# Batches 3 to 8 in pairs: one pass of the shared up product for two batches

## The edit

The loop is gone. Batches 0 and 1 are done one by one (`single`), batches 2 to 7 in pairs (`pair(a, b)`). In a pair a tile of the shared up product is one block of hidden features for both batches: each matmul streams 512 columns past a block of Wi where two streamed 256 each. Then come a's shared down products, a's expert tiles and down products (the two chunks of rows take turns by groups of features), b's expert tiles, and b's four down products. The h of both batches of the next pair is made within a pair, after the shared tile 6 and after b's expert tile 2; batch 1 makes it for batches 2 and 3, after its tiles 3 and 7. `hT_split` and `h_keep` hold two batches.

```diff
-    TURN_T = {"first": 4, "middle": 2}
-    SPLIT_X, SPLIT_T = {"first": 4, "middle": 4}, {"first": 5, "middle": 4}
-    H_TILE = 6
+    TURN_T1, SPLIT_X1, SPLIT_T1 = 4, 4, 5
+    H_TILE, H_PAIR_TILE = 6, 2
+    SINGLES = 2
...
-        hT_split = sb("hT_split", [P, 2, DC, S], FP32R)
+        hT_split = sb("hT_split", [P, 2, 2, DC, S], FP32R)
...
+        def product_slot(b, net):
+
+            if is_single(b):
+                return net
+            return b % 2 if net == SHARED else 0
+
+        def product_of_net(slot, tt, part_):
+
+            return prod_split[:, slot, part_, tt * FPT:(tt + 1) * FPT, :]
+
+        def product_of_pair(f, part_):
+
+            return prod_split[:, :, part_, f, :]
+
...
-        def over_batches(eng, body):
-
-            body("first", 0)
-            with eng.Fori(1, B - 1) as b:
-                body("middle", b)
-            body("last", B - 1)
+        def over_batches(single, pair):
+
+            for b in range(SINGLES):
+                single(b)
+            for a in range(SINGLES, B, 2):
+                pair(a, a + 1)
...
+                    if b == 1:
+                        if t == 0:
+                            x_hi(2)
+                        if t == 1:
+                            T_hi(2)
+                            keep_h(1)
+                        if t == 4:
+                            keep_h(2)
+                        if t == 6:
+                            x_hi(3)
+                        if t == 7:
+                            T_hi(3)
...
+                softmax_exp(b)
+                copy_small(b, EXPERT, 1)
+                if b == 1:
+                    hT_hi(3)
+
+            def pair(a, b):
+                more = a + 2 < B
+                sets = pieces_before(a, None)
+                g0 = tiles_before(a)
+                for f in range(FC):
+                    for n, k in sets.get(f, ()):
+                        piece_hi(n, k)
+                    gelu(g0 + f)
+                    if f > 0:
+                        prod_hi(g0 + f - 1, product_of_pair(f - 1, HI))
+                    if f == 1:
...
+                    if f == 4 and more:
+                        x_hi(a + 2)
+                    if f == 5 and more:
+                        T_hi(a + 2)
+                prod_hi(g0 + FC - 1, product_of_pair(FC - 1, HI))
+                copy_small(a, SHARED, 0)
+                copy_small(a, SHARED, 1)
+                g0 = expert_tiles(a)
+                for t in range(TPN):
+                    if t >= HALF_TILES:
+                        piece_hi(b + 1, t - HALF_TILES)
+                    gelu(g0 + t)
+                    if t > 0:
+                        prod_hi(g0 + t - 1, product_of_net(0, t - 1, HI))
+                    if t == 1 and more:
+                        x_hi(b + 2)
+                    if t == 2 and more:
+                        T_hi(b + 2)
+                prod_hi(g0 + TPN - 1, product_of_net(0, TPN - 1, HI))
+                for k in WI_HALF1:
+                    piece_hi(b + 1, k)
+                if more:
+                    hT_hi(a + 2)
+                copy_small(a, EXPERT, 0)
+                warm_exp(a)
+                softmax_exp(a)
+                copy_small(a, EXPERT, 1)
+                g0 = expert_tiles(b)
+                for t in range(TPN):
+                    if t in (1, 2):
+                        piece_hi(b + 1, WO[t - 1])
+                    gelu(g0 + t)
+                    if t > 0:
+                        prod_hi(g0 + t - 1, product_of_net(0, t - 1, HI))
+                    if t == 2 and more:
+                        keep_h(a + 2)
+                prod_hi(g0 + TPN - 1, product_of_net(0, TPN - 1, HI))
+                copy_small(b, SHARED, 0)
+                if one_part(b, EXPERT):
+                    copy_row(b)
+                else:
+                    copy_small(b, EXPERT, 0)
+                if more:
+                    hT_hi(b + 2)
+                warm_exp(b)
...
+                softmax_exp(b)
+                if not one_part(b, EXPERT):
...
+                        T_lo(1)
+                    if b == 1:
+                        if t == 0:
+                            turn_T(2)
+                        if t == 1:
+                            x_lo(2)
+                            T_lo(2)
+                        if t == 6:
+                            turn_T(3)
+                            x_lo(3)
+                        if t == 7:
+                            T_lo(3)
+                net_lo(g0 + TILES - 1, EXPERT, TPN - 1)
+                for n, k in sets.get(TILES, ()):
+                    piece_lo(n, k)
+                if b == 0:
+                    turn_g0()
+                    dve.wait_ge(g0T_done, 1)
+                    dve.wait_ge(g1_landed, 16)
+                if b == 1:
+                    h_add(3)
+                    turn_h(3)
+                sum_parts(b, SHARED, 0)
+                gate_terms(b, SHARED)
+                hT_lo(b + 1)
+                sum_parts(b, EXPERT, 0)
+                gate_terms(b, EXPERT)
+                gate_logits(b)
+                gate_shift(b)
+                sum_parts(b, SHARED, 1)
+                gate_weights(b)
+                add_up(b)
+                if b == 1:
+                    hT_lo(3)
+
+            def pair(a, b):
+                more = a + 2 < B
+                sets = pieces_before(a, None)
+                g0 = tiles_before(a)
+                for f in range(FC):
+                    for n, k in sets.get(f, ()):
+                        piece_lo(n, k)
+                    if f == H_TILE + 1 and more:
+                        h_add(a + 2)
+                        turn_h(a + 2)
+                    product(g0 + f)
+                    if f > 0:
+                        pair_lo(g0 + f - 1, f - 1)
+                    if f == 4 and more:
+                        turn_T(a + 2)
+                    if f == 5 and more:
+                        x_lo(a + 2)
+                        T_lo(a + 2)
+                pair_lo(g0 + FC - 1, FC - 1)
+                sum_parts(a, SHARED, 0)
+                gate_terms(a, SHARED)
+                sum_parts(a, SHARED, 1)
+                g0 = expert_tiles(a)
+                for t in range(TPN):
+                    if t >= HALF_TILES:
+                        piece_lo(b + 1, t - HALF_TILES)
+                    product(g0 + t)
+                    if t > 0:
+                        net_lo(g0 + t - 1, 0, t - 1)
+                    if t == 1 and more:
+                        turn_T(b + 2)
+                        x_lo(b + 2)
+                    if t == 2 and more:
+                        T_lo(b + 2)
+                net_lo(g0 + TPN - 1, 0, TPN - 1)
+                for k in WI_HALF1:
+                    piece_lo(b + 1, k)
+                sum_parts(a, EXPERT, 0)
+                gate_terms(a, EXPERT)
+                gate_logits(a)
+                if more:
+                    hT_lo(a + 2)
+                gate_shift(a)
+                gate_weights(a)
+                add_up(a)
+                g0 = expert_tiles(b)
+                for t in range(TPN):
+                    if t in (1, 2):
+                        piece_lo(b + 1, WO[t - 1])
+                    if t == H_PAIR_TILE + 1 and more:
+                        h_add(b + 2)
+                        turn_h(b + 2)
+                    product(g0 + t)
+                    if t > 0:
+                        net_lo(g0 + t - 1, 0, t - 1)
+                net_lo(g0 + TPN - 1, 0, TPN - 1)
+                sum_parts(b, SHARED, 0)
+                gate_terms(b, SHARED)
+                if not one_part(b, EXPERT):
+                    sum_parts(b, EXPERT, 0)
+                gate_terms(b, EXPERT)
+                gate_logits(b)
+                if more:
+                    hT_lo(b + 2)
+                gate_shift(b)
+                sum_parts(b, SHARED, 1)
+                gate_weights(b)
+                add_up(b)
+
...
+            def banks_of_tile(g):
+
+                wait(pe, prod_done, g - 1)
+                return enumerate(((up_gate[g % 2], gate_ready), (up_lin[g % 2], lin_ready)))
...
+            def pair_tile(a, f):
+
+                for m, (bank, ready) in banks_of_tile(tiles_before(a) + f):
+                    terms = [(c, l, r) for c in range(DC) for l, r in PASSES]
+                    for i, (c, l, r) in enumerate(terms):
+                        last = nc.tensor.matmul(bank[:, :, :], wi_split[m][:, SHARED, l, c, f * P:(f + 1) * P],
+                                                hT_split[:, :, r, c, :], start=i == 0, stop=i == len(terms) - 1)
+                    last.then_inc(ready, 1)
...
+            def single(b):
+                if b > 0:
...
+                    net_tile(b, *divmod(t, TPN))
+                    if b == 0 and t == TURN_T1:
...
+                    if b == 0 and t == H_TILE:
+                        h_product(1)
+                    if b == 1 and t == 3:
+                        h_product(2)
```

(216 more changed lines are left out.)

247 lines of the change are left out of this document (102 added, 145 removed).

## What the kernel has to compute

```python
Tb = T[itok_B_1_98 - 1]                       # one 256x256 matrix for each batch
h = x + jnp.einsum('bij,bjk->bik', Tb, x)
def ffn(h, wi0, wi1, wo):                     # wi0, wi1: 256x1024, wo: 1024x256
    return (gelu(h @ wi0) * (h @ wi1)) @ wo
shared = ffn(h, sWi0, sWi1, sWo)
expert = ffn(h, Wi0[label], Wi1[label], Wo[label])
gate_in = concatenate([expert[:, 0], shared[:, 0]], axis=-1)
w = softmax(relu(gate_in @ g0) @ g1, axis=-1)
out = h + expert * w[:, 0] + shared * w[:, 1]
```

## The kernel as it stood

| what | before |
|---|---|
| time, median of 3 runs | 300.31 us |
| the profiled execution: its time, its span | 299.43 us, 297.5 us |
| TensorE (PE) busy; its weight loads (PEld) | 293.3 us (99%); 281.1 us (94%) |
| VectorE (DVE) busy; ScalarE (ACT) busy | 224.1 us (75%); 175.1 us (59%) |
| share of TensorE in the chain that ended last | 96% |
| all waits of TensorE on other engines | 1.4 us, in the first 9 us |
| VectorE, mean of one: product with the gelu; its low part | 0.688 us; 0.682 us |
| VectorE, mean of one: low part of a weight piece; of x | 1.214 us; 0.686 us |
| VectorE, turning one T | 0.70 us |
| ScalarE, loading a function table | 1.28 us |
| granted TensorE clock | 1.0 |

### Profiler output for the unedited kernel

How to read it: one execution, slowest core, us unless ns; L and a number is a source line. 1 busy time by engine, 2 the same in 40 slices (tenths; PEclk the granted TensorE clock), 3 DMA queues, 4 the chain that set the end, 5 groups by cost and what they waited for, 6 DMA issues and landing times.

```text
span 297.5 us, 6195 instructions
## 1 busy us (share of the span) xinstructions
PE 293.3 (99%) x2192; PEld 281.1 (94%) x2192; DVE 224.1 (75%) x433; ACT 175.1 (59%) x291; POOL 20.1 (7%) x38
## 2 busy tenths in 40 slices
PE   8999999999999999999999999999999999999996
PEld 7999989999899989999899998999989999899995
DVE  2899878995778947698478985699756996678745
ACT  4688636872487524974348834587346772487532
POOL 0004310000100001000110001100020000200010
PEclk9999999999999999999999999999999999999999
DMA  5998767763525443352633535244361552210001
GB/s 164 306 360 215 184 192 211 227 206 82 130 63 185 140 142 70 106 186 98 161 83 113 169 98 149 71 141 143 103 172 40 149 199 63 86 35 0 3 0 37
DMA packets 49456, 39.30 MB, mean 132 GB/s; under 512 B 17700, under 2 KB 41124, under 8 KB 49444
## 3 DMA queue, kind: packets, MB, share of 16 engines
q1 hardware_dynamic: 48772, 38.29, 43.3%
q0 software_dynamic: 256, 0.52, 0.8%
q10 hardware_dynamic: 416, 0.33, 0.4%
HBM read 34.93 MB, written 3.93 MB: 131 GB/s over the span
## 4 chain that ended last, share of the span: by engine, by line
PE 96%; DVE 1%; issue 1%; ACT 0%; POOL 0%; POOLq 0%; ACTq 0%; DVEq 0%
PE up_gate L794 31%; PE up_lin L794 31%; PE down L809 9%; PE down L810 5%; PE spare L809 4%; PE front L809 4%; PE front L757 3%; PE front L810 2%; PE spare L810 2%; PE up_lin L847 1%; PE down L871 0%; PE down L807 0%; PE down L806 0%; DVE net_sum L712 0%; DVE out_sb L726 0%
## 5 line engine op out<-in xcount | busy, mean ns | idle before, releaser
L794 PE MATMUL up_gate<-hT_split,wi_split 128*128 128x256 f32 x768 | 102.9, 283 | 0.2 <-ACT hT_split L556 0.2
L794 PE MATMUL up_lin<-hT_split,wi_split 128*128 128x256 f32 x768 | 102.6, 283 | 0.0
L794 PEld LDWEIGHTS up_gate<-hT_split,wi_split 128*128 128x128 f32 x768 | 96.8, 192 | 0.8 <-issue 0.4
L794 PEld LDWEIGHTS up_lin<-hT_split,wi_split 128*128 128x128 f32 x768 | 96.8, 192 | 0.0
L651 DVE TENSOR_TENSOR prod<-up_lin,prod 128x512 f32<-128x512 f32 x64 | 44.0, 688 | 29.1 <-PE up_lin L794 21.1
L512 ACT ACTIVATE prod<-up_gate 128x512 f32<-128x512 f32 x64 | 38.2, 597 | 43.8 <-PE up_gate L794 29.6
L500 ACT CAST prod_split<-prod 128x512 fp32r<-128x512 f32 x64 | 39.2, 613 | 9.6 <-DVE prod L651 9.6
L636 DVE TENSOR_TENSOR prod_split<-prod,prod_split 128x512 fp32r<-128x512 f32 x64 | 43.7, 682 | 0.7
L809 PE MATMUL down<-wo_split,prod_split 128*128 128x512 f32 x120 | 42.8, 399 | 0.0
L622 DVE TENSOR_TENSOR wi_split<-raw,wi_split 128x1024 fp32r<-128x1024 f32 x32 | 38.8, 1214 | 1.3 <-ACT wi_split L479 1.2
L810 PE MATMUL down<-wo_split,prod_split 128*128 128x256 f32 x128 | 36.0, 281 | 0.0
(11 more groups left out here) (86 smaller groups left out, 266.4 us busy)
## 6 DMA issues: line engine op xcount, KB each, us to landing
raw<-in_L_cond_Wi_dram SPq DMA_DIRECT2D x32, 512.0 KB, 4.2
raw<-in_L_cond_Wo_dram SPq DMA_DIRECT2D x16, 512.0 KB, 4.2
raw<-in_L_cond_sWi_dram SPq DMA_DIRECT2D x8, 256.0 KB, 6.1
out_dram<-out_sb SPq DMA_DIRECT2D x16, 128.0 KB, 1.7
x_sb<-in_x_dram SPq DMA_DIRECT2D x7, 256.0 KB, 2.9
h_spill<-h_blocks SPq DMA_DIRECT2D x28, 64.0 KB, 1.8
hT_blocks<-h_spill SPq DMA_DIRECT2D x7, 256.0 KB, 2.8
T_blocks<-in_L_cond_T_dram SPq DMA_DIRECT2D x48, 32.0 KB, 2.5
```

Of the source, the lines that this page charges most:

```text
L794: last = nc.tensor.matmul(bank[:, j, :], wi_split[m][:, net, l, c, f * P:(f + 1) * P], hT_split[:, r, c, :], start=i == 0, stop=i == len(t ...
```

## Measured

The edit cost 7.6% of the run time.

The changed kernel takes 323.56 us (median of six runs, 322.10 to 327.52) against 300.18 us for the kernel before: ratio 1.0757, 95% interval 1.0729 to 1.0785. One of the six runs, 327.52 us, counts as slow (mean granted TensorE clock 0.974, in the others 0.984 to 0.989) and is left out of the ratio. The profiled execution took 323.74 us, its span is 321.9 us; before it was 297.5 us, so the trace has 24.4 us to explain.

What follows compares the result with a forecast made beforehand. The prediction took TensorE, 99% busy, as the bound: 300.3 us less 1.4 for wider matmuls, plus waits of 4.8, 7.2, 5 and 4, gives 319.9, set to 318 for overlap, between 309 and 324 in 8 of 10 cases.

Steps and rivals of the forecast that it cites:

- TensorE is the bound: Whole kernel: TensorE is 99% busy, so the change pays where it removes TensorE time and costs where TensorE must wait.
- The wide stream gains 1.4 us: Three pairs: 288 matmuls of 512 columns replace 576 of 256, each saving 0.005 us, 1.4 us in all.
- way to 298 us: Other side: weight loads set the 256-column step, 512 columns need some 0.22 us, waits shrink; faster by over 0.5%: 0.05.
- a's shared down products wait for a low part: After a pair's shared tiles: tile 6's low part is made behind tile 7's product; 1.6 us, three times, 4.8.
- a's expert down products wait alike: After a's expert tiles: 8.6 us of VectorE against 5.8 of TensorE, 2.8 us twice, last pair 1.6; together 7.2.
- The gate's chain of a stands in front of b's first product: At b's third expert tile: the needed product comes behind a's gate chain, about 1.7 us, three times 5.
- Batch 1 waits twice for 2 us: Batch 1: batch 3's h right after tile 7, behind T's split, 2 us; its transposed split last on VectorE, 2 us.
- The sum is 319.9: Whole kernel: 300.3 - 1.4 + 4.8 + 7.2 + 5 + 4 = 319.9 us; some waits should overlap, so 318.

## Afterwards

### Why the prediction held, and which of its sizes were off

The change made the kernel slower, 323.56 us for 300.18, because TensorE, which had hardly waited before, now waits for VectorE at fourteen places: 21.3 us of idle time, and some 7 us more that come with it, against 3.8 us that its wider matmuls save. The proof is the kernel with all its work and its pairs, in which only the order of a few instructions was changed so that what TensorE waits for stands first: 299.93 us, with 1.5 us of those waits left.

The prediction was 318 us, between 309 and 324, slower with a chance of 0.92. Below, a and b are the first and the second batch of a pair, and a low part is the second of the two parts into which an fp32 operand is split, which VectorE makes. Step by step:

- *TensorE is the bound, so only its matmuls can gain and only its waits can lose.* This held: VectorE's and ScalarE's busy times hardly moved (225.0 us for 224.1, 175.6 for 175.1).
- *The wide stream gains 1.4 us.* The mechanism was right, the size was not. The step of a 512-column matmul was taken as the rest of a pair of 512 and 256 columns, 0.235 us; streamed back to back it is 0.227 (six in 1.36 us). With two streams of 256 columns put back the kernel took 327.13 us, so the gain is 3.6 us; the rows give 288 x 0.0133 = 3.8. The prediction's way to 298 us had the step at some 0.22 us, nearer than its own sum, but let the waits shrink to what the stream gains, and they were 21.3 us.
- *a's shared down products wait for a low part behind the last tile's product: 1.6 us, three times.* It was 1.45 each time in idle time, and 1.62 from the end of the last tile's stream to the first down product. With that low part ahead of the product there was no such wait.
- *a's expert down products wait alike, 2.8, 2.8 and 1.6 us.* They waited 2.16, 2.16 and 1.45. The work was added up by the mean time of an instruction, 0.68 us, but VectorE's like instructions follow each other by 0.60 us (114.83 to 115.44). With the low parts made first in both places the kernel took 314.46 us, 9.1 less.
- *The gate's chain of a stands in front of b's first product: 1.7 us, three times.* It was 1.81, 1.85 and 1.48. The chain stands there on two engines: in the first pair ScalarE's gelu, behind a's exponentials and a table load of 1.28 us, ended at 148.15, and VectorE began the product at 148.52. With that gelu and product ahead of the softmax, together with the other reorderings, this wait was gone from the pairs.
- *Batch 1 waits twice for 2 us, for batch 3's h and for its transposed copy.* No row stood behind these two figures, but the waits were 2.10 and 2.27. With another order in batch 1 alone the kernel took 318.94 us, 4.6 us less.
- *The sum is 319.9, and some of the waits should overlap, so 318.* This step failed: all eleven waits stand in the trace one after the other in TensorE's own order, 19.6 us of idle time for the 21 that were forecast. And three costs were left out, 8.5 us together. Emptying and filling TensorE adds some 0.26 us to each wait, 3.6 together. Behind two of the waits, of 2.27 and 2.16 us, the granted clock was 0.61 and 0.51 for a while, which cost 3.2 us. And three more waits make 1.7 us: two of 0.19 for the low part of T, and one of 1.32 in batch 1, for a product behind batch 0's sums. These began at 42.08 us where they had begun at 40.39, as VectorE had stood 2.80 us instead of 1.14 for a DMA ahead of them; why that transfer ended later isn't shown.
- *The range.* That 323.56 us lies inside it, 0.4 us below its upper end, is in part luck: the stream's gain was forecast 2.4 us too small and the waits 1.4 too large, which makes up for almost half of the 8.5 us that were left out.

The Trainium skill says, in "TensorE: Matmul & The Clock Gate", section "Architectural detail: the array is 16× 32×32, not 1× 128×128", that ScalarE and VectorE take their instructions strictly in order, while TensorE may only pull weight loads ahead. The trace of the changed kernel agrees: ScalarE stood idle for 3.20 us until its last gelu at 113.41, though the input of the high part behind it in line had been there since 111.95, and VectorE stood idle until its last product at 114.83, though the low part behind it, which TensorE needed next, had its input from 114.51.

The kernel with all the reorderings shows one thing more: the wide stream's 3.6 us do not make it faster than the kernel before (299.93 us for 300.18). In its first pair 71.38 us pass from the first tile to that of the next pair, where two batches took 71.58 before; of the 1.28 us that the stream gains there, 1.1 go in seven breaks of less than 0.4 us each, mostly at the changes from tiles to h and from tiles to down products. Whether these can be closed was not tried.

### What to carry to other kernels

Where one engine is busy for 99% of the span, the gain of a change like this is bounded by the few nanoseconds that it takes from each instruction (here 13 ns at 288 matmuls, 3.8 us), while each new direct dependence on another engine costs the latency of that engine's chain (here 1.3 to 2.3 us at twelve places). So ask of each place where the busy engine now takes up the product of its own last tile: which instructions make it (here on ScalarE and on VectorE), and what stands ahead of them in their engines' order. When such a wait shows in the profile, look at the order first: an instruction that waits for the newest tile should not stand ahead of one whose input is there and whose result is awaited.

### What the runs showed of the hardware

- The step of a matmul in these rows was 0.120 us at 256 columns and 0.227 us at 512, at a granted clock of 1.00: one matmul of 512 takes 0.013 us less than two of 256. The Trainium skill's "TensorE: Matmul & The Clock Gate", section "Back-to-back issue gap", gives 262 and 518 cycles as the gap of an isolated matmul, by estimate 0.109 and 0.216 us at 2.4 GHz, and some 131 ns at 512 columns for a stream of weight loads and matmuls. The rows lie 0.011 us above the first two and far above the third, so the measurement is used.
- In the changed kernel waits of 2.16 and 2.27 us were followed by a lower granted clock in two of four cases of about that length: the mean was 0.61 from 89.2 to 93.6 us and 0.51 from 212.8 to 216.0, about the lower of the two levels (1.2 GHz of 2.4) in the second. Behind the waits that ended at 73.93 and 135.77 the clock stayed at 1.00. In the traces of three kernels with a part of the loss (the low parts first; two streams of 256; batch 1 in another order) seven of ten waits of 2.10 to 2.38 us were followed by such a stretch, and the same wait went either way: in front of a's first expert down products the one of 2.16 left the clock at 1.00, and with only batch 1's order changed the one of 2.17 was followed by 0.50 from 130.4 to 133.7 us. So the price of a wait of this length can't be told from its own length alone; where the clock fell in the changed kernel it cost 1.7 and 1.5 us more.
